# Temporal product on rounded high and low parts, three products each, with the order of stages adapted

## The diff under test

The temporal sums get a high part (ScalarE, rounded to float32r) and a low part (GpSimd, the rest) at the start of each pass, the weights `wt` get theirs once, after the first pass, and the temporal product becomes three float32r products in place of each plain fp32 one. The drain after the last tile keeps the plain product. The order of the stages is changed on all four engines, and with it the list of fills; among others the first temporal half now stands behind lags 2 and 3, the second residual of the second half behind all of `add_carried`, and the rounding of the next modulation later on ScalarE and GpSimd.

```diff
--- before.py
+++ after.py
@@ -61,11 +61,11 @@
 
 
 ACT_FILLS = fills("""
-    n1:0 grows:0-1 n2:0-1 yT:0-1 w1:0-1 carry:0 soma:0 carry:1 soma:1
+    n1:0 grows:0 n2:0-1 grows:1 yT:0-1 w1:0-1 carry:0 soma:0 carry:1 soma:1
 """)
 DVE_FILLS = fills("""
-    lag0:0-1 modT:0 lag0:2-8 lag1:0-1 state0:0-1 lag1:2 state0:2-5 lag1:3-5 state1:0-1 lag1:6 state1:2-5
-    lag1:7-8 carryT:0-2
+    lag0:0-2 modT:0 lag0:3-8 lag1:0-1 state0:0-1 lag1:2 state0:2-5 lag1:3-4 state1:0-1 lag1:5-7 state1:2-5
+    lag1:8 carryT:0-2
 """)
 HELD_FILLS = fills("""
     temp:0-1 out:0-1 wg:0-1 w2:0-1
@@ -177,6 +177,8 @@
         ws = sb("ws", [P, 2, EH, E], F32R)
         wn2 = sb("wn2", [2 * H, D])
         wt = sb("wt", [P, EH, E])
+        wts = sb("wts", [P, 2, EH, E], F32R)
+        temporal_parts = sb("temporal_parts", [P, 2, EH, TOK], F32R)
         wo = sb("wo", [P, EH, E])
         cols = sb("cols", [P, 10])
         bgc, bsc, btc = (cols[:, 2 * i:2 * i + 2] for i in range(3))
@@ -271,6 +273,10 @@
         mod_loaded = sem("mod_loaded")
         blend_loaded = sem("blend_loaded")
         const_loaded = sem("const_loaded")
+        wt_high = sem("wt_high")
+        wt_low = sem("wt_low")
+        temporal_high_ready = sem("temporal_high_ready")
+        temporal_low_ready = sem("temporal_low_ready")
         onehot_loaded = sem("onehot_loaded")
         ids_loaded = sem("ids_loaded")
         pool_const = sem("pool_const")
@@ -551,9 +557,13 @@
                     pe.wait_ge(g_ready, EH * (s.n + 1) if s.heavy else EH * s.n)
                 if s is not SECOND:
                     pe.wait_ge(out_ready, PAIRS * (s.n - 2) + 2 * (e + 1))
+                if s is SECOND:
+                    pe.wait_ge(wt_low, 1)
+                pe.wait_ge(temporal_high_ready, s.n)
+                pe.wait_ge(temporal_low_ready, s.n)
                 for k in range(EH):
-                    last = pe.matmul(xbank[e][:], wt[:, k, e * P:(e + 1) * P], flat(temporal[1 - s.par][:, k, :, :]),
-                                     start=(k == 0), stop=(k == EH - 1))
+                    last = split_matmul(xbank[e][:], lambda a: wts[:, a, k, e * P:(e + 1) * P],
+                                        lambda a: temporal_parts[:, a, k, :], k == 0, k == EH - 1)
                 last.then_inc(held_filled, 1)
 
             def tail_out(s, h):
@@ -709,49 +719,50 @@
 
                 heavy(lag_banks, 0, 0, 2)
                 if s is FIRST:
-                    front_soma(FILL, 0)
+                    pe.wait_ge(dve_const, dve_step("decays"))
+                heavy(lag_banks, 0, 2, 3)
                 heavy(mod_turned)
                 if s is FIRST:
-                    pe.wait_ge(dve_const, dve_step("decays"))
+                    front_soma(FILL, 0)
+                heavy(lag_banks, 0, 3, 4)
                 tail(tail_temporal, 0)
                 if s is FIRST:
                     front_soma(FILL, 1)
-                heavy(lag_banks, 0, 2, 5)
+                front(front_n1)
+                heavy(lag_banks, 0, 4, 5)
+                tail(tail_temporal, 1)
+                heavy(g_rows, 0)
+                heavy(lag_banks, 0, 5, 6)
                 if s is FIRST:
                     biases_by_language()
-                front(front_n1)
-                tail(tail_temporal, 1)
-                heavy(g_rows, 0)
-                heavy(lag_banks, 0, 5, 7)
+                heavy(lag_banks, 0, 6, 7)
                 tail(tail_out, 0)
                 tail(tail_out, 1)
                 heavy(lag_banks, 0, 7, 9)
-                heavy(lag_banks, 1, 0, 1)
+                heavy(lag_banks, 1, 0, 2)
+                front(front_mod)
+                heavy(states, 0, 0)
                 front(front_gate, 0, 0)
+                heavy(lag_banks, 1, 2, 3)
                 heavy(g_rows, 1)
-                heavy(lag_banks, 1, 1, 2)
-                heavy(states, 0, 0)
-                front(front_mod)
-                heavy(lag_banks, 1, 2, 3)
+                tail(tail_yT, 0)
                 front(front_gate, 0, 1)
-                tail(tail_yT, 0)
                 heavy(states, 0, 1)
                 heavy(states, 0, 2)
+                front(front_gate, 1, 0)
                 tail(tail_yT, 1)
                 heavy(lag_banks, 1, 3, 5)
-                front(front_gate, 1, 0)
                 front(front_gate, 1, 1)
                 tail(tail_w1, 0)
-                heavy(lag_banks, 1, 5, 6)
                 tail(tail_w1, 1)
                 tail(tail_w2, 0)
                 heavy(states, 1, 0)
                 heavy(carried, 0)
-                heavy(lag_banks, 1, 6, 7)
+                heavy(lag_banks, 1, 5, 8)
                 front(front_soma, 0)
                 heavy(states, 1, 1)
                 heavy(states, 1, 2)
-                heavy(lag_banks, 1, 7, 9)
+                heavy(lag_banks, 1, 8, 9)
                 tail(tail_w2, 1)
                 heavy(carried, 1)
                 heavy(carried_T, 0)
@@ -815,6 +826,12 @@
             def a_bank(s, name, k=0):
                 return s.act_bank(abank, name, k)
 
+            def temporal_high(s):
+                act.wait_ge(held_filled, s.x0)
+                act.wait_ge(dve_taken, s.v0)
+                act.activation(temporal_parts[:, 0, :, :], temporal[1 - s.par][:].rearrange("c e b t -> c e (b t)"), ACT.Copy)\
+                    .then_inc(temporal_high_ready, 1)
+
             def temporal_gate(s, e):
                 if e == 0:
                     act.wait_ge(dve_taken, s.v0)
@@ -939,24 +956,25 @@
                         stage(s, *k)
 
                 front(x_high)
+                tail(temporal_high)
                 tail(temporal_gate, 0)
                 tail(temporal_gate, 1)
                 front(front_hidden)
                 tail(out_squares, 0)
+                if s is FIRST:
+                    biases_by_language()
+                heavy(g_rows, 0)
                 tail(out_squares, 1)
-                heavy(g_rows, 0)
+                front(front_mod)
                 heavy(g_rows, 1)
-                front(front_mod)
+                front(front_gate, 0)
                 tail(y_turned, 0)
                 tail(y_turned, 1)
-                if s is FIRST:
-                    biases_by_language()
-                front(front_gate, 0)
                 tail(adapter_hidden, 0)
+                front(front_gate, 1)
                 tail(adapter_hidden, 1)
-                front(front_gate, 1)
+                heavy(carried, 0)
                 front(mod_high)
-                heavy(carried, 0)
                 front(front_soma, 0)
                 heavy(carried, 1)
                 front(front_soma, 1)
@@ -1009,6 +1027,8 @@
                 lag_weight(name)
             front_soma(FILL, 1)
             one_pass(FIRST)
+            act.wait_ge(const_loaded, 16 * CONST_LOADS)
+            act.activation(wts[:, 0, :, :], wt[:], ACT.Copy).then_inc(wt_high, 1)
             one_pass(SECOND)
             for n in range(2, TILES - 2):
                 one_pass(full_pass(n))
@@ -1038,6 +1058,11 @@
                 pool.wait_ge(mods_high, s.n + 2)
                 rest(mods[1 - s.par][:, 1, :, :], mod[1 - s.par][:], mods[1 - s.par][:, 0, :, :], mods_low)
 
+            def temporal_low(s):
+                pool.wait_ge(temporal_high_ready, s.n)
+                exact = temporal[1 - s.par][:].rearrange("c e b t -> c e (b t)")
+                rest(temporal_parts[:, 1, :, :], exact, temporal_parts[:, 0, :, :], temporal_low_ready)
+
             def x_plus_beta(s):
                 m = s.n - 1
                 pool.wait_ge(xn_loaded, 16 * s.n)
@@ -1097,6 +1122,7 @@
                     if s.front:
                         stage(s, *k)
 
+                tail(temporal_low)
                 heavy(add_lags, 0, 1, 2)
                 tail(x_plus_beta)
                 heavy(add_lags, 0, 2, 3)
@@ -1106,13 +1132,12 @@
                 heavy(add_lags, 0, 5, 7)
                 tail(first_rstd, 1)
                 tail(y_sum, 0)
-                heavy(add_lags, 0, 7, 8)
+                heavy(add_lags, 0, 7, 9)
+                heavy(add_lags, 1, 1, 2)
                 tail(y_sum, 1)
-                heavy(add_lags, 0, 8, 9)
-                heavy(add_lags, 1, 1, 5)
+                heavy(add_lags, 1, 2, 7)
+                tail(second_rstd, 0)
                 front(mod_low)
-                heavy(add_lags, 1, 5, 7)
-                tail(second_rstd, 0)
                 heavy(add_lags, 1, 7, 9)
                 tail(second_rstd, 1)
 
@@ -1147,6 +1172,8 @@
                 rest(lagw[:, 1, lag, :], lagw_raw[:, i, :], lagw[:, 0, lag, :], pool_const)
             one_pass(FIRST)
             pool.wait_ge(const_loaded, 16 * CONST_LOADS)
+            pool.wait_ge(wt_high, 1)
+            rest(wts[:, 1, :, :], wt[:], wts[:, 0, :, :], wt_low)
             one_pass(SECOND)
             for n in range(2, TILES - 2):
                 one_pass(full_pass(n))
@@ -1338,20 +1365,18 @@
                     if s.front:
```

(23 more changed lines are left out.)

## What the kernel has to compute

```python
ctx = causal_ema(x, tau_ctx)
wg = sigmoid(einsum('btc,ec->bte', concatenate([x, ctx], -1), Wg) + bg)
gated = x * wg
h1 = gelu(einsum('btc,hc->bth', x, Wn1) + bn1)
mod = 0.5 + sigmoid(einsum('bth,dh->btd', h1, Wn2) + bn2)
traces = vmap(lambda tau, m: causal_ema(gated * m[..., None], tau))(tau_raws, moveaxis(mod, -1, 0))
temporal = einsum('dbtc,dc->btc', traces, softmax(blend, axis=0))
gate = sigmoid(einsum('btc,ec->bte', temporal, Wtemp) + btemp)     # the product that the change touches
soma = gelu(einsum('btc,ec->bte', x, Wsoma) + bsoma)
out = einsum('btc,ec->bte', soma * gate, Wout)
x = x + layernorm(out) * gamma + beta
# then an adapter with W1, W2 by language, a second layernorm and the second residual
```

## The kernel as it stood

| | |
|---|---|
| time, median of 3 runs | 801.05 us (800.97 to 804.22) |
| profiled execution: time / span | 801.59 us / 799.8 us |
| granted TensorE clock, mean | 0.992 |
| PE busy | 769.5 us (96%) |
| DVE (VectorE) busy | 616.2 us (77%) |
| ACT (ScalarE) busy | 338.0 us (42%) |
| POOL (GpSimd) busy | 568.9 us (71%) |
| chain that ended last | PE 63%, DVE 26%, issue 6% |
| temporal product L555, 128x512 f32, x120 records | 57.9 us busy, 605 ns mean |
| gate product L428 xbank<-xs,wg, 128x512, x360 records | 95.1 us busy, 406 ns mean |
| soma product L428 abank<-xs,ws, 128x512, x192 records | 54.0 us busy, 416 ns mean |
| POOL idle before the sums at L1062, released by DVE prod L1191 | 111.6 us |

### Profiler output for the unedited kernel

How to read it: one execution, slowest core, us unless ns; L and a number is a source line. 1 busy time by engine, 2 the same in 40 slices (tenths; PEclk the granted TensorE clock), 3 DMA queues, 4 the chain that set the end, 5 groups by cost and what they waited for, 6 DMA issues and landing times.

```text
span 799.8 us, 15556 instructions
## 1 busy us (share of the span) xinstructions
PE 769.5 (96%) x4817; PEld 593.8 (74%) x4817; DVE 616.2 (77%) x1412; ACT 338.0 (42%) x669; POOL 568.9 (71%) x650
## 2 busy tenths in 40 slices
PE   6999999999999999999999999999999999999983
PEld 4777778687776877778677786877778687777752
DVE  6787786968778787777968778797777968778764
ACT  7534433444443443533444443444434444443321
POOL 4767868587776867868587776858768587776853
PEclk9999999999999999999999999999999999999997
DMA  3212142331413324142332413224141332313332
GB/s 119 80 56 77 44 128 67 91 121 43 131 47 113 93 54 132 47 126 67 94 118 53 130 40 122 81 64 125 48 136 54 105 106 55 132 42 99 83 106 69
DMA packets 79056, 69.98 MB, mean 87 GB/s; under 512 B 40307, under 2 KB 66686, under 8 KB 78974
## 3 DMA queue, kind: packets, MB, share of 16 engines
q1 hardware_dynamic: 78830, 68.86, 29.1%
q10 hardware_dynamic: 144, 0.13, 0.1%
HBM read 60.57 MB, written 8.39 MB: 86 GB/s over the span
## 4 chain that ended last, share of the span: by engine, by line
PE 63%; DVE 26%; issue 6%; SPq 2%; ACT 1%; DMA 1%; POOL 1%; DVEq 0%; ACTq 0%; POOLq 0%
PE vbank L428 14%; PE xbank L428 11%; PE xbank L555 7%; PE xbank L565 6%; PE vbank L613 6%; DVE blended L1310 6%; PE vbank L461 5%; PE abank L585 3%; DVE stats L1226 3%; DVE prod L1189 3%; DVE xbank L1271 3%; DVE y L1287 3%; DVE xbank L1276 2%; PE abank L513 2%; PE xbank L597 2%
## 5 line engine op out<-in xcount | busy, mean ns | idle before, releaser
L1062 POOL TENSOR_TENSOR temporal<-temporal,prod 128x480 f32<-128x480 f32 (+14 forms) x480 | 352.0, 733 | 144.9 <-DVE prod L1191 111.6
L428 PE MATMUL vbank<-mods,lagw 128*128 128x512 f32 (+8 forms) x864 | 225.3, 376 | 0.7 <-POOL mods L1030 0.7
L428 PEld LDWEIGHTS vbank<-mods,lagw 128*128 128x128 f32 x864 | 139.1, 189 | 33.0 <-issue 16.5
L1189 DVE TENSOR_TENSOR prod<-vbank,g 128x480 f32<-128x480 f32 (+7 forms) x256 | 136.7, 534 | 17.8 <-PE vbank L461 11.6
L1310 DVE TENSOR_TENSOR blended<-vbank,bw 128x512 f32<-128x512 f32 x192 | 121.8, 683 | 30.5 <-PE vbank L613 30.3
L613 PE MATMUL vbank<-grows,modrows 64*128 64x256 f32 x768 | 100.8, 394 | 1.5 <-DVE prod L1189 0.9
L428 PE MATMUL xbank<-xs,wg 128*128 128x512 f32 x360 | 95.1, 406 | 0.0
L1085 POOL TENSOR_TENSOR rows<-y,rows 128x1024 f32<-128x1024 f32 x30 | 71.5, 2384 | 27.7 <-DVE y L1256 26.5
L461 PE MATMUL vbank<-mod,lagw_far 128*128 128x32 f32 (+6 forms) x448 | 90.7, 284 | 0.0
L613 PEld LDWEIGHTS vbank<-grows,modrows 64*128 64x128 f32 x768 | 68.7, 186 | 22.5 <-issue 12.7
L461 PEld LDWEIGHTS vbank<-mod,lagw_far 128*128 128x128 f32 x448 | 80.3, 188 | 2.9
(11 more groups left out here) (137 smaller groups left out, 1143.0 us busy)
## 6 DMA issues: line engine op xcount, KB each, us to landing
rows<-in_rows SPq DMA_DIRECT2D x128, 192.0 KB, 3.3
w<-in_w SPq DMA_DIRECT2D x256, 64.0 KB, 2.7
xT<-in_xT SPq DMA_DIRECT2D x16, 512.0 KB, 3.9
xn<-in_x SPq DMA_DIRECT2D x16, 512.0 KB, 3.8
out_dram<-y SPq DMA_DIRECT2D x15, 512.0 KB, 3.0
blended<-in_wgT SPq DMA_DIRECT2D x1, 512.0 KB, 5.1
out_dram<-y SPq DMA_DIRECT2D x2, 256.0 KB, 2.2
blended<-in_wsT SPq DMA_DIRECT2D x1, 256.0 KB, 4.2
```

The costliest lines, as they stand in the source:

```text
L428: last = pe.matmul(out, w(a), x(b), start=start and i == 0, stop=stop and i == 2)
L1062: pool.tensor_tensor(to, to, frm, ALU.add).then_inc(lags_added, 1)
L1189: last = dve.tensor_tensor(to[:, :, NK * j:T], bank[:, :, NK * j:T], g[s.par][:, e, :, 0:T - NK * j], ALU.mult)
```

## Forecast, written ahead of the run

TensorE, busy for 96% of the span, was taken as the bound: 801 - 12 (shorter product) + 13 (waiting for the parts), less 6 to 8 regained by the new order, gave about 796 us, range 787 to 807.

## Measured

Run time went up by 3.4%.

The changed kernel takes 828.56 us (828.34 to 832.12) against 801.38 us before (800.97 to 804.22), a ratio of 1.034 with a 95% interval of 1.031 to 1.038. It is slower by 27 us; 796 us were forecast, and the range ended at 807. One pass of the kernel before takes 47.7 us, not 48.1: the temporal products of its 15 tiles start between 61.8 and 730.3 us, at 14 equal distances. In the kernel after the distance is 49.3 us.

What follows compares the result with a forecast made beforehand.

Steps and rivals of the forecast that it cites:

- The new order wins back 6 to 8 us: TensorE's small waits and weight loads at the seam of two tiles: the reordering regains 6 to 8 us of them.
- TensorE waits 0.9 us a tile for the parts, 13 us in all: Ahead of the temporal product: rounding takes about 3.3 us, other TensorE work fills part, leaving 0.9 us per tile, 13 us.
- The rounding's work fits GpSimd's 29% of idle time and costs nothing of its own: GpSimd's low part: 2.2 us more per tile fits its idle time; later lag sums and first rstd were given no price.
- The shorter product frees 0.80 us a tile, 12 us in all: Temporal product on TensorE: 3.63 us becomes the gate product's 2.83 us, freeing 0.80 us in each of 15 tiles, 12 us.
- The strongest way to the other side: GpSimd's low part delays lag sums and first norm, TensorE waits 1.5 us or more per tile: about 810 us; slower had 0.20.

## Looking back

### Why the prediction was wrong

The kernel became 27 us slower, 828.6 against 801.4 us. It was forecast to be 5 us faster. The runs lead from one to the other in four steps, each one the difference of two measured kernels (beside them the kernel before took 801.4, 802.5 and 802.9 us, so a row is good to about 1 us):

| step | us |
|---|---|
| the new order, with the plain product (817.3 against 802.5) | +14.8 |
| the twelve float32r products in place of the plain ones, no rounding (808.3 against 817.3) | -9.0 |
| the rounding on ScalarE and GpSimd, with nobody waiting for it (814.9 against 808.3) | +6.6 |
| TensorE waits for the rounded parts (828.6 against 814.9) | +13.7 |
| sum | +26.1 |

The main cause is that TensorE, busy for 96% of the span before, now stands idle: 61.6 in place of 30.3 us, while its work shrank by only 4.1 us. It waits 19.6 us for the parts of the temporal sums, and 15.5 us in two places of the new order. By the runs, rounding and waiting cost 20.2 us, the order 14.8 us, and the shorter product gives 9.0 us back.

**The new order wins back 6 to 8 us: this step failed, and it is the largest miss.** The only row behind it is a wait of 0.25 us ahead of the turned modulation; what the new order could cost was put at nothing, without a reason. With the new order alone the kernel took 817.3 us, 14.8 us more. The small wait did go (3.4 us in all), and by the distances of the passes about 0.27 us a tile, some 4 us, was won back; but TensorE got two new waits, 9.0 us for the adapter's hidden rows and 6.5 us for the blended states, and some 5 us more were lost in the first pass and behind the last temporal product, for a cause that stays open. The diff shows where the two waits come from: a lag of the second half no longer stands between the two halves of the first adapter product, and lag 7 no longer stands behind the last states. With these two lags back in their places, the changed kernel took 817.4 us, 11.2 us less, and both waits were gone. Two durations of the trace before would have shown the first: ScalarE takes 1.27 us for the hidden rows, and TensorE, with the lag gone, has only the second half of the adapter product to fill them, 1.05 us.

**TensorE waits 0.9 us a tile for the parts, 13 us in all: right in kind, too small by a third.** The trace has 19.6 us, 1.3 us a tile, 1.7 in the first. The changed kernel without rounding and without the wait was 20.2 us faster. The high part started where expected, right behind the last addition, but from there to the product it took 3.7 us and not 3.4: the low part took 2.37 in place of 2.18 us, and the hand-overs between the engines (0.04, 0.07 and 0.14 us) were longer than the sum allowed.

**The rounding's work fits GpSimd's 29% of idle time and costs nothing of its own: right for this kernel only because the wait hides it.** The forecast saw that the lag sums and the first rstd would come later, and gave that no price in its sum. With the wait alone removed the kernel took 814.9 us, 13.7 us less and not 20: the low part takes 2.37 us at the very head of GpSimd's queue, ahead of the lag sums, behind which stand the two rstd that release y, and the chain then ran through exactly these, lag sums, rstd, y, then TensorE. There VectorE waited 19.0 us for rstd; in the kernel after it is 1.1 us. So the 6.6 us are the price of a second path just under the first. The idle time of an engine over the whole span does not say that the stretch ahead of a given result has any.

**The shorter product frees 0.80 us a tile, 12 us in all: right in direction, too large.** In the new order it gave 9.0 us, 0.60 us a tile. The 0.80 us set two halves that stand apart (3.63 us) against a gate product whose twelve stand in one row of the chain (2.83 us). Standing apart as well, the two new halves took 1.62 and 1.40 us, 3.02 us, which leaves 0.61 us. The busy time of the products says the same, 57.9 us before and 49.0 us after, 8.9 us. In the order of before, with no rounding, it gave only 6.7 us, and TensorE's whole busy time fell by 7.2 us; why less arrives there is not shown.

On the count of passes: by the busy times a plain product took 0.97 us (57.9 us for 60) and a rounded one 0.27 us (49.0 us for 180), so a plain one is worth about 3.5 rounded ones. The Trainium skill, "FP8 and Floating Point Precision", TensorE Precision Notes, has true fp32 go through the array in four passes. By that, and with one pass assumed for a rounded product, the change takes 16 passes per tile down to 12; an estimate by that page is a quarter off the 57.9 us, 14 us. The trace has 8.9 us off, so the measurement decides, and it is less.

Put together, the sum of the prediction with the measured terms comes out: 796 + 22 (order, +15 in place of -7) + 7 (rounding and wait, 20 in place of 13) + 3 (product, 9 in place of 12) = 828 us. The strongest way to the other side that was named has GpSimd's low part ahead of all lag sums, the first norm late, a wait of 1.5 us or more a tile, and 810 us. The late norm showed only with the wait for the parts removed; in the changed kernel neither it nor a lack of product slots (VectorE waits 1.2 us in all for them) holds anything up, and the order's own cost was not in it.

### What to carry to other kernels

Price a reordering like any other part of a change: on the engine that never stops, look at each place where two dependent stages move together, and put the releasing engine's duration against the work that is left in between. A low part or a cast that is added at the head of a slack engine's queue can cost what stands behind it in that queue, whatever its idle share; a longer wait elsewhere may hide that, and removing the wait then gives less than its length. Where a split product replaces a plain one, set the saving (here 6.7 to 9.0 us) against the latency of the rounding, which comes anew in each tile (here 20.2 us), before anything is built.

### What the runs showed of the hardware

A stop of TensorE of 3.3 us in each tile cost more than itself. With the rounding in the order of before, the clock was granted at 0.50 to 0.59 in the 2.9 us behind the stop in 14 of 15 tiles, at its lower level of 1.2 GHz for most or all of that time, in six of them for 2.8 us more, and the half product that ran then took 2.90 us in place of 1.62. Expected were 831 us, measured 876.0. The kernel with the short product in the same order, with no rounding and no wait, took 796.1 us, 80 us less; 48 us of these are idle time, about what TensorE waits (50.0 us), and 33 us are TensorE's products taking longer. Stops of 1.3 us in the kernel after left the clock at 1.00, and there rounding and wait cost 20.2 us against 19.6 us of waiting, about its length and no more.
